# Token-weight loads issued from ScalarE's DMA queue instead of the sync engine's

### Which function is being tuned?

```python
x = x                                  # (32, 3, 112, 112) float32
patches = patchify(x, 16)              # (32, 49, 768)
h = einsum('nld,md->nlm', patches, W) + b          # W: (256, 768)
h = h + attention(layernorm(h))        # 16 heads of 64, linear attention with decay
h = h + experts(layernorm(h))          # 32 routed experts, top 8, and 2 shared
```

### Which lines change?

The three loads of token weights leave the sync engine's list and stand at the head of ScalarE's, ahead of its first wait. The patches and everything behind them stay with the sync engine, in the same order. Sizes, destinations and semaphores are the same.

```diff
--- before.py
+++ after.py
@@ -397,9 +397,6 @@
                 for i, (k0, k1) in enumerate(PARTS):
                     cols = slice(k0 * BT, k1 * BT)
                     sp.dma_start(patch_raw[b % 2][:, cols], patches[:, b, cols]).then_inc(s_patch_in[b % 2][i], 16)
-                    if b == 0:
-                        cols = slice(k0 * D, k1 * D)
-                        sp.dma_start(tok_raw[:, cols], w_tok[:, cols]).then_inc(s_tokw_in[i], 16)
 
             load_patches(0)
             sp.dma_start(par[:, :], params).then_inc(s_params_in, 16)
@@ -1392,6 +1389,9 @@
 
         @block.scalar
         def _(act):
+
+            for i, (k0, k1) in enumerate(PARTS):
+                act.dma_start(tok_raw[:, k0 * D:k1 * D], w_tok[:, k0 * D:k1 * D]).then_inc(s_tokw_in[i], 16)
 
             act.wait_ge(s_warm, 1)
             act.activation(warm_out, warm_in, ACT.Copy)
```

### What did one profiled run look like?

The page is one execution under the profiler, slowest core; times in us unless marked ns, Lnnn a source line. Parts: engine busy times, 40 slices in busy tenths (PEclk is TensorE's granted clock), DMA queues, the critical chain, the costliest instruction groups (busy, mean ns, idle before and its releaser), DMA issues.

```text
span 765.5 us, 17419 instructions
## 1 busy us (share of the span) xinstructions
PE 733.8 (96%) x5768; PEld 716.1 (94%) x5768; DVE 569.0 (74%) x1405; ACT 364.2 (48%) x769; POOL 369.3 (48%) x340
## 2 busy tenths in 40 slices
PE   6878999999999999998799999999999999999998
PEld 6778999999999998988799999999999999999997
DVE  5887878877777772488887768678777786787776
ACT  6455222222222224876356465565564655655643
POOL 5563899638538407773633433333334333333342
PEclk9989999999999999999999999999999999999999
DMA  7500655443142311000335345443344443454323
GB/s 266 175 1 8 214 194 197 160 165 137 65 155 94 117 41 42 1 1 7 98 105 198 106 140 181 159 159 112 121 169 159 159 132 107 162 165 162 130 64 105
DMA packets 43722, 94.39 MB, mean 123 GB/s; under 512 B 4640, under 2 KB 22176, under 8 KB 43680
## 3 DMA queue, kind: packets, MB, share of 16 engines
q1 hardware_dynamic: 43680, 93.85, 35.7%
HBM read 75.25 MB, written 18.58 MB: 123 GB/s over the span
## 4 chain that ended last, share of the span: by engine, by line
PE 87%; DVE 9%; issue 1%; ACT 1%; POOL 1%; DMA 1%; SPq 0%; DVEq 0%; ACTq 0%
PE bank L535 15%; PE bank L537 14%; PE bank L536 14%; PE bank L868 10%; PE bank L870 10%; PE bank L869 10%; PE bank L639 4%; PE bank L667 3%; PE bank L644 3%; PE bank L626 2%; DVE moving_parts L960 1%; DMA gated_heads<-in_w_tok 1%; PE bank L568 1%; PE bank L576 1%; DVE small L1052 1%
## 5 line engine op out<-in xcount | busy, mean ns | idle before, releaser
L1869 POOL TENSOR_TENSOR gated_heads<-gated_heads,weights_tok_out 128x392 f32<-128x392 f32 x128 | 129.6, 1034 | 244.0 <-ACT gated_heads L1654 200.1
L1290 DVE TENSOR_TENSOR token_store<-bank,token_store 128x392 f32<-128x392 f32 x136 | 70.2, 557 | 82.1 <-PE bank L537 82.1
L1654 ACT ACTIVATE gated_heads<-bank 128x392 f32<-128x392 f32 x128 | 61.0, 511 | 104.4 <-PE bank L870 103.6
L535 PE MATMUL bank<-moving_parts,weights_tok_out 128*128 128x392 f32 x240 | 84.8, 353 | 9.6 <-DVE moving_parts L960 6.9
L1473 ACT ACTIVATE work<-bank,small 128x392 f32<-128x392 f32 x32 | 18.9, 589 | 123.6 <-DVE gated_heads L1143 123.6
L535 PE MATMUL bank<-xn_hi,weights_even 128*128 128x392 f32 x160 | 59.3, 371 | 4.7 <-DVE work L1247 2.8
L535 PEld LDWEIGHTS bank<-moving_parts,weights_tok_out 128*128 128x128 f32 x240 | 46.0, 191 | 11.2 <-issue 7.1
L536 PE MATMUL bank<-xn_hi,weights_even 128*128 128x392 f32 x160 | 56.0, 350 | 0.0
L537 PE MATMUL bank<-xn_lo,weights_even 128*128 128x392 f32 x160 | 55.7, 348 | 0.0
L1622 ACT ACTIVATE bank<-bank 128x392 f32<-128x392 f32 x64 | 29.6, 481 | 41.9 <-PE bank L870 41.6
L537 PE MATMUL bank<-moving_parts,weights_even 128*128 128x392 f32 x144 | 49.2, 341 | 0.0
(11 more groups left out here) (228 smaller groups left out, 2352.2 us busy)
## 6 DMA issues: line engine op xcount, KB each, us to landing
weights_tok_out<-comb_dram SPq DMA_DIRECT2D x128, 196.0 KB, 3.5
weights_raw<-in_w_ffn SPq DMA_DIRECT2D x17, 768.0 KB, 6.0
weights_raw<-in_w_qkvg SPq DMA_DIRECT2D x8, 512.0 KB, 4.8
sum_in_even<-in_w_ffn SPq DMA_DIRECT2D x8, 512.0 KB, 4.3
weights_raw<-in_w_ffn SPq DMA_DIRECT2D x8, 512.0 KB, 4.1
operand_sums<-sum_in_even SPq DMA_DIRECT2D x8, 512.0 KB, 2.7
operand_sums<-sum_out_even SPq DMA_DIRECT2D x8, 512.0 KB, 2.7
operand_sums<-weights_raw SPq DMA_DIRECT2D x8, 512.0 KB, 4.2
```

Of the source, the lines that this page charges most:

```text
L535: pe.matmul(dst, wl, xh, start=first, stop=False)
L1290: ins = dve.tensor_tensor(acc(b, m), bank[first_bank + m][:, 0:BT], acc(b, m), ALU.add)
L1654: act.activation(silu_g[t][e], bank[e if t == 0 else 2 + e][:, 0:BT], ACT.Silu).then_inc(s_silu_done, 1)
L1869: pool.tensor_tensor(weighted[t][e], silu_g[t][e], comb[t][:, e * BT:(e + 1) * BT], ALU.mult).then_inc(s_weighted_done, 1)
```

### How fast was the old version?

| what | value |
|---|---|
| time, median of 3 runs | 767.77 us (767.35 to 768.38) |
| the profiled execution's own time | 767.3 us |
| its span in the trace | 765.5 us |
| PE busy | 733.8 us (96%) |
| DVE busy | 569.0 us (74%) |
| ACT busy | 364.2 us (48%) |
| POOL busy | 369.3 us (48%) |
| chain that ended last: PE, DVE, DMA | 87%, 9%, 1% |

### What was expected?

The prediction took the arrival of data, six loads issued in one train on the sync queue, to bound the kernel's head. Its sum was 767.77 - 1.4 (last load's gain) = 766.4 us, range 765.1 to 767.6.

### Faster or slower?

About level: a run takes 0.21% less time than it did.

The kernel takes 766.03 us, the median of 13 runs (765.08 to 767.80), against 767.62 us of 13 runs of the kernel before (766.76 to 769.48). The ratio is 0.9979 with a 95% interval of 0.9971 to 0.9988: 1.6 us faster, between 0.9 and 2.2. In a second set of 11 runs it took 766.58 us against 767.85, 1.3 us faster.

What follows compares the result with a forecast made beforehand.

Steps and rivals of the forecast that it cites:

- likeliest case: Whole kernel: time within 0.2% of before, chance 0.52; faster by over 0.2% had 0.42, slower by over 0.2% had 0.06.
- The last weights land 1.4 us earlier: Kernel head: the third load of token weights, landing at 9.05 us before, gains 1.4 us from split issue.
- The full rate from about 2.5 us: Kernel head: loads would move at 400 GB/s from about 2.5 us, instead of 211 and 159 until 4.5 us.
- the 7.4 us that it reckoned: Kernel head: all six loads would be in at about 7.4 us, 1.6 us earlier, if the rate is full.
- the sum itself: Kernel head: the 1.94 MB of the six loads at 400 GB/s take 4.9 us.
- The share that those patches take: Kernel head: the second block's patches, issued earlier too, take back part of the rate; no separate size given.
- ScalarE's first split is 0.1 us later and costs nothing: Kernel head: three issues before ScalarE's table load move its first split from 3.55 to 3.65 us, off the chain.
- What the load gains reaches the end nearly whole, as the chain behind it waits for no other load: After the last weights: VectorE, GpSimd, later TensorE wait for no load outside the train; nearly all 1.4 us stays.
- Nothing for TensorE's clock: Whole kernel: the sum, 767.77 - 1.4, held no term for TensorE's granted clock.

### Why was the prediction right in its sum, and where its steps were off?

Main cause. The change makes the kernel 1.6 us faster (767.62 to 766.03, 0.9971 to 0.9988) for two reasons that follow one another. The last token weights land about 0.8 us earlier, since their load is no longer issued sixth in one train (ScalarE's split of chunk 3 at 8.27 instead of 9.06 us). And VectorE, so much earlier, gets two subtractions for the third block (the pair) nearly done before GpSimd begins a cast that used to hold them up: 1.04 us for the pair instead of 2.75 in the profiled executions. With the kernel before untouched but for a wait that keeps this cast behind the pair, the time fell from 767.55 to 766.33 us. With the change made but GpSimd kept busy beside the pair, it was 766.98 us, 0.6 below before, and not clear of the noise (ratio 0.9986 to 1.0004). With the change and the wait together it was 765.42 against 767.85 us, 2.4 faster.

The forecast was 766.4 us (765.1 to 767.6), which holds the time. Its likeliest case was a change within 0.2% (0.52, against 0.42 for faster by more); the measured 0.21% lies at that line. Its steps fared differently:

- *The last weights land 1.4 us earlier.* Wrong in size: 0.79 us in the profile, 0.85 to 0.88 in three others with the change and the second block's patches not held. The full rate from about 2.5 us was right (some 400 GB/s). The bytes were later than the 7.4 us that it reckoned, and data moved is not yet data landed: with the second block's patches held back, the bytes were all moved by 7.75 us and ScalarE's split began at 8.10. A small part is in the sum itself: 1944 KB of 1024 bytes are 1.99 MB, not 1.94, which is 0.1 us at 400 GB/s. The share that those patches take, which the forecast also named, costs at most 0.17 us.
- *ScalarE's first split is 0.1 us later and costs nothing.* It was 0.56 us later (4.11 against 3.55), since the first weights took 3.3 us from issue to landing instead of 2.3. It cost nothing: ScalarE still waited 0.69 us for the second part.
- *What the load gains reaches the end nearly whole, as the chain behind it waits for no other load.* For the load's lead alone that held for the first 26 us: with GpSimd kept busy beside the pair, the last weights led by 0.86 us and ScalarE's split for the third block by 0.88, but an instruction at 716 us by 0.50 only. And the forecast took the rows of VectorE behind the load as lengths that move along. One of them was a wait in disguise: the pair's 2.75 us held about 1.7 us of standing still behind GpSimd, whose cast had just waited 4.15 us for the first attention weights, a load from outside the train. A shift of 0.8 us against a cast tied to that load was enough to set the pair free. This step failed, and it failed to the good side.
- *Nothing for TensorE's clock.* The forecast had no term for it. In the profile after, the shorter low stretch at 50 us gave 0.93 us and the new one at 66 us took 1.50, a net loss of 0.57 us in the lead of ScalarE's instructions.

So the sum came out near by luck, for another reason than the one given: 1.4 was forecast from the load alone, and the profiled execution has 0.79 from the load, 1.74 from the pair and 0.57 lost to the clock, 1.96 us by 74 us. The median's 1.6 us is less; a reason that one profile shows is that not every execution gets past GpSimd: in a second profile of the same kernel the pair took 1.87 us, caught by GpSimd's subtraction, and that execution, which also had more of TensorE's low clock, took 767.56 us.

What stays open is what brings the second low stretch of TensorE's clock, and why the first chunk of attention weights lands at 19.4 us in one execution and at 21.0 in another.

### What carries over to other kernels?

Splitting a train of loads over two issuing queues gained here about what the hole in the DMA rate was worth (0.8 us), and not the issue time that it saved (1.4 us): read the rate in slices before counting issue times, and count the landing behind the last bytes. Before letting a gain run through a chain, look for instructions in it that are longer than others of the same shape; they may be waiting for another engine, and a small shift can lengthen or free them. Where two engines meet at such a place by chance, one wait that fixes their order can be worth nearly as much as the change itself: here it brought 1.2 us alone.

### What did the runs show of the hardware that was not expected?

VectorE's subtraction of 128x392 float32 from two tensors in SBUF takes 562 ns alone, and 1387 to 1441 ns when it is caught by a GpSimd cast or subtraction. The order of the rows is one after the other, not side by side: in the kernel before, GpSimd's cast from 21.20 to 22.24 us, VectorE's first subtraction to 22.66, GpSimd's subtraction to 23.54, VectorE's second to 23.97. The Trainium skill, page "SBUF — State Buffer", section "SBUF: two separate sides", says that VectorE with two SBUF inputs and a GpSimd instruction that reads SBUF contend for one pair of ports, and that the one that starts first holds it for the whole instruction. The traces agree in seven profiles: 1.04 us for the pair where GpSimd starts later (three), 1.87 us where it was caught by one instruction (two), and 2.73 and 2.75 us where it was caught by two.

A load that is issued first is not thereby landed sooner: the first weights, issued at 0.75 us with the patches on the other queue, landed 3.3 us later; issued at 1.19 us behind the patches on one queue, they landed 2.3 us later, and so 0.6 us sooner in the kernel's time. Why was not tested.
